# The 3x3 convolution on four row tiles of TensorE: blocks of four rows by two columns

### What is the reference?

```python
x = x + conv_ref(gn(x), L0_conv_weight)              # layer 0
x = x + conv3x3(gn(x), L1_conv_filters) + L1_conv_bias   # layer 1, SAME, 16 -> 16 channels

# conv_ref: A = weight through a DCT over the 16 channels, X = gn(x) through the same DCT,
#           out[N,D,n,:] = sum over d of A[D,d,k] X[N,d,n,k], and the inverse DCT over k
# gn: normalised over 8 groups of two channels, per image, eps 1e-5
```

### What does the change do?

The array is taken as four tiles of 32 rows. A partition now holds one of 4 rows x 2 columns x 16 channels, and the 128 free positions are row quadruples; tile `r` (partitions 32r to 32r+31) holds row `r` of every quadruple. Each matmul of `own_rows` uses one tile and gives all output rows that this row touches inside the quadruple (two or three, up to 192 columns); `row_before` and `row_after` give the two that lie in neighbouring quadruples. A region is eight columns of the whole image in one bank; in phase `p` tile `r` works on region `p - r`, so that the four tiles write to four different banks. Five banks go to the convolution and a ring of three to the forward transform beside it (four before), which takes one group per phase, from phase 12 on. The layouts of the image in SBUF, the spilled transposed `x` (units of four groups) and the stores (17 per image instead of 34) follow the new blocks. The products of the other stages are the same in number and size.

```diff
-TH = TW // 2
-PAIRS = H // 2
-HALVES = PAIRS // P
+UW = 2
+US = TW // UW
+TILES = 4
+TROWS = P // TILES
-RW = 32
+RW = TW
-PAIR_BANKS = 2
-F_BANKS = 2 * PAIR_BANKS
+C_BANKS = 5
+F_RING = 3
-STAGES = 4
+STAGES = 2
+PER_STAGE = 4
-XTS = 8
+XTS = 12
+LEAD = 7
-F_AT = 6
-F_EVERY = 2
+F_AT = 12
...
         class Forward:
+            def t_at(self, g):
+                return max(g, 2 * g - 2)
+
+            def p_at(self, g):
+                return 2 * g + 3
...
+            def wait_bank(self, pe, at):
+
+                user = at - self.ring
+                if user == 2 * NG - 2:
+                    user -= self.ring
+                if user in (0, 1, 2):
+                    wait_centred(pe, user)
+                elif user > 2:
+                    if user % 2:
+                        reach(pe, f_lo, (user - 3) // 2 + 1)
+                    else:
+                        wait_centred(pe, (user + 2) // 2)
...
+        def region(j):
+
+            w0 = RW * j - REGION_LAG
+            pieces = []
+            for t in range(max(US * j - 1, 0), min(US * (j + 1), W // UW)):
+                first = UW * t - 1
+                a, z = max(first, w0, 0), min(first + OW, w0 + RW, W)
+                pieces.append((t // US, t % US, a - w0, a - first, z - first))
+            return pieces
...
+        def split_goal(p):
+
+            return min(p + 1 + LEAD, NG)
...
-                                for s, t_part in passes:
-                                    for r in range(2):
-                                        nc.tensor.matmul(
-                                            banks[r][:, at * C:(at + hi - lo) * C],
-                                            h_ring[:, g % HSLOTS, s, u, at_row:at_row + P],
-                                            t_part[:, r, lo * C:hi * C],
-                                            start=(i == 0 and s == 0 and t_part is taps_hi), stop=False,
-                                            skip_group_check=True)
...
+                    def weights(r, piece, s, shift):
+                        g, u = piece[:2]
+                        return h_ring[TROWS * r:TROWS * (r + 1), g % HSLOTS, s, u, 1 + shift:1 + shift + P]
...
+                    def own_rows(r, j, piece, s, t_part, begins):
+                        low, high = max(r - 1, 0), min(r + 1, TILES - 1)
+                        return nc.tensor.matmul(
+                            cells(j, low, high - low + 1, piece), weights(r, piece, s, 0),
+                            tap(t_part, r, low - r, high - low + 1, piece),
+                            start=begins, stop=False, skip_group_check=True)
+
+                    def row_before(j, piece, s, t_part):
+                        return nc.tensor.matmul(
+                            cells(j, TILES - 1, 1, piece), weights(0, piece, s, 1), tap(t_part, 0, -1, 1, piece),
+                            start=False, stop=False, skip_group_check=True)
+
+                    def row_after(j, piece, s, t_part, ends):
+                        return nc.tensor.matmul(
+                            cells(j, 0, 1, piece), weights(TILES - 1, piece, s, -1), tap(t_part, TILES - 1, 1, 1, piece),
+                            start=False, stop=ends, skip_group_check=True)
+
+                    def phase(p):
+                        tiles = tiles_at(p)
+                        for i in range(max(len(PIECES[p - r]) for r in tiles)):
+                            for s, t_part in passes:
+                                for r in tiles:
+                                    pieces = PIECES[p - r]
+                                    if i < len(pieces):
+                                        ends = i == len(pieces) - 1 and s == 1
+                                        own = own_rows(r, p - r, pieces[i], s, t_part,
+                                                       r == 0 and i == 0 and s == 0 and t_part is taps_hi)
...
+                    for p in range(PHASES):
+                        reach(pe, c_lo, min(p + 1, NG))
+                        if C_BANKS <= p < REGIONS:
+                            reach(pe, c_out, p - C_BANKS + 1)
+                        if p > 0:
+                            reach(pe, c_turn, turns(p - 1))
+                        phase(p)
+                        if following is not None:
+                            if p == 2:
+                                reach(pe, y_dve, Y_TAPS + 1)
+                                x_means_pe(pe)
+                            if p == 6:
+                                x_variances_pe(pe)
+                            if p == F_AT:
+                                reach(pe, x_dve, X_DONE)
+                            for g in forward_groups(p):
+                                beside.on_pe(pe, g)
...
-                                reach(act, c_product, HALVES * ((g - HSLOTS + 1) // RG + 1))
+                                reach(act, c_turn, turns(g - HSLOTS + 1 + TILES - 1))
```

More of the change, by code:

```diff
@@ L79, in shape_constants @@
     put("dct", dct.reshape(P, P))
-    idct = np.zeros((2, C, TH, 2, TH, C))
-    for r in range(2):
-        for t in range(TH):
-            idct[r, :, t, r, t, :] = m
+    idct = np.zeros((2, C, 2, UW, 2, 2, UW, C))
+    for a in range(2):
+        for r in range(2):
+            for t in range(UW):
+                idct[a, :, r, t, a, r, t, :] = m
     put("idct", idct.reshape(P, P))
@@ L192, in build @@
         a_kept = [sem(f"a_kept{i}") for i in range(2 * GB)]
-        xt_kept = [sem(f"xt_kept{i}") for i in range(XTS // 2)]
+        xt_kept = [sem(f"xt_kept{i}") for i in range(XT_UNITS)]
         f_transposed, f_copied, f_even, f_odd = (sem(n) for n in ("f_transposed", "f_copied", "f_even", "f_odd"))
@@ L355, in _ @@
                 for q in range(TW):
-                    r, n = divmod(q, TH)
-                    sets = [(0, r + 1), (1, r), (2, 0) if r else (3, 2)]
+                    n = q % UW
                     for dw in range(3):
-                        at = (n - dw + 2) * C
-                        for t_set, dh in sets:
-                            act.dma_start(taps[q * C:(q + 1) * C, t_set, at:at + C], filters[dh, dw, :, :])\
+                        for dh in range(3):
+                            at = ((2 - dh) * OW + n - dw + 2) * C
+                            act.dma_start(taps[q * C:(q + 1) * C, at:at + C], filters[dh, dw, :, :])\
                                .then_inc(taps_in, 16)
@@ L490, in f_rows @@
         def f_rows(g):
-            return xt_pairs[:, g // 2 % (XTS // 2), :, g % 2 * PAIRS:(g % 2 + 1) * PAIRS]
+            return xt_units[:, g // GB % XT_UNITS, :, g % GB * P:(g % GB + 1) * P]
         def load_a(sp, k):
[L495 to L500, removed]
-        def keep(sp, m):
[L504 to L511, removed]
+            rows = a_dram[k, :, :, :].rearrange("(i c) s o -> i (c s o)", c=CHUNKS)
+            sp.dma_start(a_ring[:, k % 2, :, :, :].rearrange("p c s o -> p (c s o)"), rows).then_inc(a_in[k % 2], 16)
+        A_LOADED = 16
+        def keep(sp, m):
+            reach(sp, f_even, GB // 2 * (m + 1))
+            reach(sp, f_odd, GB // 2 * (m + 1))
+            for u in range(US):
+                part = slice(u * UW * C, (u + 1) * UW * C)
+                sp.dma_start(t_rows[:, :, m, u, :], xt_units[part, m % XT_UNITS, :, :])\
+                  .then_inc(xt_kept[m % XT_UNITS], 16)
+        KEPT = 16 * US
         def all_kept(eng):
-            for i in range(XTS // 2):
-                reach(eng, xt_kept[i], KEPT * (NG // XTS))
+            for i in range(XT_UNITS):
+                reach(eng, xt_kept[i], KEPT * len(range(i, NB, XT_UNITS)))
         def restage(sp, j):
             sp.dma_start(residual[j % QUADS].rearrange("p g w -> p (g w)"),
-                         t_dram[:, GB // 2 * j:GB // 2 * (j + 1), :, :, :].rearrange("p m u g i -> p (m u g i)"))\
+                         t_dram[:, j, :, :, :].rearrange("p u g i -> p (u g i)"))\
               .then_inc(restage_in[j % QUADS], 16)
@@ L631, in _ @@
                 load_a(sp, 1)
-                for m in range(NG // 2):
+                for m in range(NB):
                     keep(sp, m)
@@ L658, in build, with columns, tiles_at, turns @@
         Y_SHIFT = Y_VARIANCE + 5
-        Y_SCALED = Y_SHIFT + 9
+        Y_SCALED = Y_SHIFT + 8
         Y_TAPS = Y_SCALED + 2
[L662 to L686, removed]
+        REGIONS = W // RW + 1
+        PHASES = REGIONS + TILES - 1
+        STORES = -(-REGIONS // PER_STAGE)
+        def region(j):
[6 more added lines that the diff above has]
+            return pieces
+        PIECES = [region(j) for j in range(REGIONS)]
+        def columns(j, wide):
+            return max(wide * j - REGION_LAG, 0), min(wide * (j + 1) - REGION_LAG, W)
+        def tiles_at(p):
+            return [r for r in range(TILES) if 0 <= p - r < REGIONS]
+        def turns(p):
+            return sum(len(tiles_at(q)) for q in range(p + 1))
+        def split_goal(p):
```

(119 more changed lines are left out.)

212 lines of the change are left out of this document (64 added, 148 removed).

### What did one profiled run look like?

One profiled execution on the slowest core, in us unless ns is written; L12 is line 12 of the kernel. 1 busy time (PEld: TensorE's weight loads), 2 busy tenths in 40 slices (PEclk: granted clock), 3 DMA queues, 4 the chain that ended last, 5 costly groups with the idle time before them and its releaser, 6 DMA issues. The chain is left out here.

```text
span 3963.5 us, 100745 instructions
## 1 busy us (share of the span) xinstructions
PE 3713.5 (94%) x44214; PEld 2704.6 (68%) x44214; DVE 2480.3 (63%) x3911; ACT 1726.3 (44%) x2722; POOL 0.2 (0%) x4
## 2 busy tenths in 40 slices
PE   3799989999899999999899998999989999999989
PEld 2484579746796459955699456984679645895559
DVE  6754687447774397744976468754777439772296
ACT  3551267313672147611575025730367214761156
POOL 0000000000000000000000000000000000000000
PEclk9899989999999999999999999999999999999999
DMA  7876447754577447765478644775547754673334
GB/s 275 281 205 233 179 146 260 258 203 181 173 260 258 183 149 237 255 256 191 139 246 277 235 172 138 259 267 210 191 160 258 258 199 149 223 260 128 148 112 158
DMA packets 264898, 829.34 MB, mean 209 GB/s; under 512 B 31888, under 2 KB 35984, under 8 KB 240912
## 3 DMA queue, kind: packets, MB, share of 16 engines
q1 hardware_dynamic: 261904, 822.82, 60.2%
q10 hardware_dynamic: 2560, 0.08, 0.0%
HBM read 537.58 MB, written 285.21 MB: 208 GB/s over the span
## 5 line engine op out<-in xcount | busy, mean ns | idle before, releaser
L808 PE MATMUL banks<-image,arena 128*128 128x512 f16 (+1 forms) x6864 | 1336.2, 358 | 18.3 <-PEq L726 14.1
L808 PEld LDWEIGHTS banks<-image,arena 128*128 128x128 f16 x6864 | 673.9, 98 | 679.9 <-issue 22.6
L891 PE MATMUL banks<-taps_hi,arena 128*128 128x96 f16 (+2 forms) x9216 | 608.3, 205 | 56.8 <-DVE stage L1089 23.6
L966 DVE COPY image<-banks 128x512 f32<-128x512 f32 x120 | 83.0, 692 | 842.2 <-PE banks L808 842.2
L891 PEld LDWEIGHTS banks<-taps_hi,arena 128*128 128x128 f16 x9216 | 535.2, 100 | 66.0 <-issue 58.7
L926 ACT ACTIVATE image<-banks 128x512 f32<-128x512 f32 x120 | 71.7, 597 | 1144.3 <-PE banks L808 1144.3
L891 PE MATMUL banks<-taps_lo,arena 128*128 128x96 f16 (+2 forms) x4608 | 553.3, 205 | 4.8 <-issue 4.8
L582 PE MATMUL banks<-dct_scaled,transposed 128*128 128x128 f32 x4096 | 542.8, 276 | 2.6 <-DVE image L621 2.6
L1073 DVE TENSOR_TENSOR arena<-image,arena 128x512 f16<-128x512 f32 x512 | 353.8, 694 | 284.2 <-ACT image L949 284.0
L856 PE MATMUL banks<-transposed,idct_scaled 128*128 128x512 f32 x1024 | 520.3, 594 | 0.0
L582 PEld LDWEIGHTS banks<-dct_scaled,transposed 128*128 128x128 f32 x4096 | 498.6, 192 | 4.9 <-issue 4.9
(11 more groups left out here) (109 smaller groups left out, 4324.6 us busy)
## 6 DMA issues: line engine op xcount, KB each, us to landing
image<-in_x SPq DMA_DIRECT2D x256, 512.0 KB, 6.2
arena<-a_split SPq DMA_DIRECT2D x256, 512.0 KB, 4.7
x_transposed<-transposed SPq DMA_DIRECT2D x512, 256.0 KB, 4.5
out<-stage SPq DMA_DIRECT2D x240, 512.0 KB, 4.2
arena<-x_transposed SPq DMA_DIRECT2D x72, 1024.0 KB, 4.8
stage<-in_x SPq DMA_DIRECT2D x28, 2048.0 KB, 7.7
transposed<-in_x SPq DMA_DIRECT2D x28, 2048.0 KB, 7.7
stage<-x_transposed SPq DMA_DIRECT2D x56, 1024.0 KB, 4.9
```

Of the source, the lines that this page charges most:

```text
L808: last = nc.tensor.matmul(bank, a_ring[:, k % 2, c, w_part, o * P:(o + 1) * P], Z16[:, part, c, x_part, k, :], start=(c == 0 and w_part == ...
L891: nc.tensor.matmul(banks[r][:, at * C:(at + hi - lo) * C], h_ring[:, g % HSLOTS, s, u, at_row:at_row + P], t_part[:, r, lo * C:hi * C], st ...
```

### How long did it take before?

| | before |
|---|---|
| time, median of 3 | 3966.94 us (3959.45 to 3973.39) |
| profiled execution, its own time | 3965.28 us |
| its span | 3963.5 us |
| PE, PEld busy | 3713.5 us (94%), 2704.6 us (68%) |
| DVE, ACT busy | 2480.3 us (63%), 1726.3 us (44%) |
| DMA | 829.34 MB, mean 209 GB/s |
| L891 matmuls with `taps_hi`, `taps_lo` | 9216 and 4608 |
| L808 matmuls, 128x512 f16 | 6864, busy 1336.2 us |

### What was expected?

PE was taken to bound the convolution beside the next transform; groups falling from 3.1 to 2.75-2.8 us would save 17 us per image, seven times, about 120 us, giving 3848 us, range 3770 to 3960.

### What happened to the run time?

New time over old: 1.1166, so slower.

The changed kernel is slower: 4417.0 us median of 4 runs (4408.39 to 4441.27) against 3964.68 us; the ratio on record is 1.1166, 95% interval 1.1134 to 1.1198 (the two medians alone give 1.114). The mean granted TensorE clock fell from 0.976 to 0.919.

What follows compares the result with a forecast made beforehand.

Steps and rivals of the forecast that it cites:

- four row quarters on four banks run at once: Convolution on PE: row tiles on different banks stream together, 0.08 us per 192-column pass, about 1.15 us per group.
- PE thus sheds some 0.45 us per group, to about 2.6 us: Convolution beside the next image's transform: PE time per eight-column group falls from 3.1 us, despite 90 matmuls instead of 54.
- 209 less 17: Convolution stage beside the next transform: 0.3 us saved over some 56 groups, 17 us per image, seven times.
- the prediction's strongest way for the change to be slower: Convolution stage: shared banks and phase waits become round trips, 3.3 us a group, about 4050 us; chance of slower 0.17.
- the expected gain of about 120 us: Whole kernel: groups at 2.75 to 2.8 us save 17 us per image, seven times.
- these parts: Stage start, where ACT normalises first, and leftover transform at the end stay; last image, held by ACT, gains little.
- the lengths of ACT's instructions beside the convolution: ACT beside the convolution: normalising passes of 0.80 us, a copy of 0.60 us, a centring of 0.69 us.
- ACT, which was to hold the group at 2.75 us: Convolution groups: ACT needs 2.55 us each; with more waiting between engines, a group takes 2.75 to 2.8 us.

### Why was the prediction wrong?

The main cause of the slowdown is the supply of instructions to TensorE. The change puts 5760 convolution matmuls, each with its own weight load, into an image in place of 3456. Over the program that is 36,864 more records on TensorE (a record is one matmul or one weight load), and 497 instruction packets of 16 KB, 256 records each, instead of 352. At more than half of the block ends of a convolution stage TensorE stands still for 0.3 to 3.3 us, mostly until 2.2 to 2.8 us after the next packet began to move: 44.7 us in one stage against 5.1 us before. Halving the columns of every convolution matmul, with the instructions kept, left the time at 4413.3 us against 4417.0 us; making the same columns of four matmuls a pass instead of six brought 4061.6 us; four a pass with blocks not cut at the region's edges, which is fewer matmuls than in the kernel before, brought 3933.6 us; and splitting the convolution matmuls of the kernel before in two, without anything of the change, brought 4675.1 us with the same stops, though about a third of that loss, by an estimate from the starts, is the dearer start of short matmuls. The two kernels with four matmuls a pass leave out the products of neighbouring quadruples, so no faster kernel with whole results is shown.

Point by point:

- Right: four row quarters on four banks run at once. The prediction took 0.08 us for a whole block and pass and about 1.15 us for a group's convolution; the trace has 0.087 us and about 1.1 us, in place of 1.6 us.
- Wrong, and the step that failed: "PE thus sheds some 0.45 us per group, to about 2.6 us". The prediction counted the extra matmuls (90 instead of 54 a group) and charged them only with what it costs the array to start them. It did not charge their delivery. Measured over 32 groups in the middle of a stage, a group takes 3.8 to 4.1 us in the seven stages; it was 3.1 us before. At 102 matmuls with their loads a group needs 0.8 block of 256 records. Instruction packets in the convolution stages started no closer than 3.2 us to each other in any of these traces, and in the last image, where the time stayed the same with half of the columns, 45 blocks took 189.7 us, 4.2 us each.
- What the kernel before already showed: PE stops that no semaphore ended, of 0.2 to 0.8 us in the middle of its stage, some 500 matmuls apart, as in the line below, and 352 packets on its instruction queue. Its last image used 27 blocks in 116.6 us, 4.3 us each: it stood close to that rate already. By the 4.2 us a block that the last image of the changed kernel took, 51 blocks a stage would be 214 us, where the prediction hoped for about 192 us (209 less 17). The third stage took 260 us, 5.1 us a block, so the rate of the blocks alone is not all of it.

```profile
1591.94 0.18 PE L891 MATMUL banks<-taps_hi,arena 128*128 128x48 f16 x1 [0.53 <-issue]
```

- Wrong: the prediction's strongest way for the change to be slower. It was given as round trips through the three shared banks and the wait of each phase for the one before, 4050 us. With those left in and the instructions cut, the kernel took 3933.6 us.
- Too high even without the stops: the expected gain of about 120 us. With fewer matmuls than before and the same columns on the four quarters, the kernel gained 24 us over the kernel before in one run of each. In the middle of a stage a group took 2.79 to 2.94 us (2.75 to 2.8 us were expected), against 3.1 us before, but that holds for some 50 groups and not for 56: four more, beside the last convolution steps, take 10.3 us against 6.2 us in the kernel before, the last nine take 14.3 us against 11.9 us with the transform's ring of three banks, and the last image takes 9 us longer. The prediction took these parts as unchanged or as small gains.
- Right: the lengths of ACT's instructions beside the convolution (801, 597 and 683 ns). But ACT, which was to hold the group at 2.75 us, waited for TensorE's DCT products instead, 71.1 us in one stage.

Open: why blocks come no faster. Data traffic alone doesn't explain it: in the last image of the changed kernel the DMA engines are busy 24%, in the third stage 61%, and the median distance of instruction packets is 4.1 and 4.4 us. Also open is how much of the seven longer stages, where the granted clock was 0.85 to 0.88, is the clock rather than the stops: only in the last image, where half of the columns at half of the clock took as long, was the clock seen not to set the time.

### What carries over to other kernels?

Count records as well as columns: for a stage of many short matmuls, each with its weight load, divide the records by 256 and set the blocks beside the stage's length, at the 4.2 us each that the last image showed here (whether another kernel gets the same rate is not shown). Where the product comes near it, as here with 51 blocks, 214 us, in a stage that was hoped to take 192 us, tiling the array finer turned time in the array into time without instructions, and what helped was fewer, longer matmuls (three rows in one, no cuts at region edges). PE idle time that ends in "issue", at regular distances of about 128 matmuls or a multiple, is the sign to look for.

### What did the runs show of the hardware that was not expected?

- Instruction blocks: 16,384 bytes for 256 records, one at least 3.2 us after the other in the convolution stages; where TensorE stopped in the third stage of the changed kernel, it resumed 2.2 to 2.8 us after a packet's start in nine cases of ten, though the packet itself takes only 0.9 to 1.0 us in most cases.
- Starts on four row tiles: 18 matmuls with their loads in 0.16 us, some 8 to 9 ns each, at 32 to 96 columns. The issue of instructions that are at hand was not what held the stage.
- The granted clock fell to 0.50 (1.2 GHz) for the whole last image when the columns were halved, after stops and short matmuls, and the image took 189.1 us against 189.7 us at 0.67.
- Copies from PSUM to the image tile, same 128x512 size, got slower with the new layout: on ACT from 597 to 743 ns, on DVE from 692 to 732 ns. The contiguous runs that they write went from four to two floats, 16 to 8 bytes. They are off the path (the mixing products bound that stage). The Trainium skill, SBUF — State Buffer, section Door 1: The DMA port swizzle, says that SBUF has lines of 16 bytes and that every access that crosses to a new line pays; the direction agrees, but no run here varied the run length alone.
